# Decoder layer on eight cores: where the mask's addend, two rows of Wo's sum and the context's values are worked out

## What was changed

The addend of the mask (with `idb` and `rank`) moves from ahead of step 0 into step 9. Of Wo's eight rows the last two are rounded and summed by VectorE, in steps 5 and 9; GpSimd lifts two rows in the steps instead of four, ScalarE sums five in the steps instead of seven. The steps of the first two pairs of heads get two fillers instead of one. The values of the context are projected in two halves of 128 columns, one product in each of 16 steps, where one product of 256 columns stood in every second step; steps with a product have no filler.

```diff
 def context_product(step):
...
-    at = step - (TOTAL_AT + 2)
-    if 0 <= at < KC:
-        return 1, at
-    at -= KC
-    return (2, at // 2) if 0 <= at < 2 * KC and at % 2 == 0 else None
+    group, k = divmod(step - (TOTAL_AT + 2), KC)
+    return (1 + group, k) if 0 <= group < CTX_GROUPS - 1 else None
...
-LIFTS_HEAD, LIFT_STEPS = 4, (1, 3, 5, 7)
-SUM_STEPS, TOTAL_AT = (2, 4, 7, 10, 13, 16, 19), 22
+MASK_AT = 9
+ROWS_DVE, ROWS_DVE_AT = 2, (5, 9)
+LIFTS_HEAD, LIFT_STEPS = 4, (1, 5)
+SUM_STEPS, TOTAL_AT = (2, 6, 10, 14, 18), 22
...
-CTX_AT, CTX_END = TOTAL_AT - KC, TOTAL_AT + 2 + 3 * KC
+CTX_AT, CTX_GROUPS = TOTAL_AT - KC, 4
+CTX_END = TOTAL_AT + 2 + (CTX_GROUPS - 1) * KC
...
-                    mm = pe.matmul(psC[:, 2 * C:2 * C + KV], cf[:, k].rearrange("p a c -> p (a c)"), wv[:, k, :],
+                    half = slice((i - 2) * KV // 2, (i - 1) * KV // 2)
+                    mm = pe.matmul(psC[:, 2 * C + half.start:2 * C + half.stop], cf[:, k].rearrange("p a c -> p (a c)"), wv[:, k, half],
                                    start=(k == 0), stop=(k == KC - 1))
...
                 if h < 2:
-                    fill(1, spare)
+                    fill(2, spare)
...
-                    pe.wait_ge(summed_o, ROWS_O)
+                    pe.wait_ge(summed_act, ROWS_O - ROWS_DVE)
+                    pe.wait_ge(summed_dve, ROWS_DVE)
...
+            def sum_row(j):
+                dve.wait_ge(nat_o_in[j], 16)
+                round_row(dve, nat_o[j], step_o[:, j:j + 1]).then_inc(rounded_dve, 1)
+                dve.wait_ge(rounded_dve, j - (ROWS_O - ROWS_DVE) + 1)
+                dve.tensor_reduce(wsum_o[:, 1 + j:2 + j], nat_o[j], AX.X, ALU.add, apply_absolute_value=True).then_inc(summed_dve, 1)
...
             for w in range(FIRST):
                 maxima(w)
-            dve.wait_ge(mask_in, 16)
-            dve.tensor_scalar(mb[:], mk[:], -MASKED, MASKED, ALU.mult, ALU.add)
-            dve.tensor_copy(idb[:], idf[:]).then_inc(fixed, 1)
-            for e in range(E):
-                dve.memset(rank[:, e:e + 1], float(E - e))
             for step in range(STEPS):
...
+                if step == MASK_AT:
+                    dve.wait_ge(mask_in, 16)
+                    dve.tensor_scalar(mb[:], mk[:], -MASKED, MASKED, ALU.mult, ALU.add)
+                    dve.tensor_copy(idb[:], idf[:]).then_inc(fixed, 1)
+                    for e in range(E):
+                        dve.memset(rank[:, e:e + 1], float(E - e))
+                if step in ROWS_DVE_AT:
+                    sum_row(ROWS_O - ROWS_DVE + ROWS_DVE_AT.index(step))
```

More of the change, by code:

```diff
@@ L939, in attend_and_finish @@
         done = [sem(f"done{i}") for i in range(RAW_RING)]
-        wo_total, lifted, summed_o, wo_scaled = (sem(n) for n in ("wo_total", "lifted", "summed_o", "wo_scaled"))
+        wo_total, lifted, summed_act, wo_scaled = (sem(n) for n in ("wo_total", "lifted", "summed_act", "wo_scaled"))
+        rounded_dve, summed_dve = sem("rounded_dve"), sem("summed_dve")
         ctx_in, whole_in, ctx_full = sem("ctx_in"), sem("whole_in"), sem("ctx_full")
@@ L1162, in project_context @@
                 else:
-                    mm = pe.matmul(psC[:, 2 * C:2 * C + KV], cf[:, k].rearrange("p a c -> p (a c)"), wv[:, k, :],
+                    half = slice((i - 2) * KV // 2, (i - 1) * KV // 2)
+                    mm = pe.matmul(psC[:, 2 * C + half.start:2 * C + half.stop], cf[:, k].rearrange("p a c -> p (a c)"), wv[:, k, half],
                                    start=(k == 0), stop=(k == KC - 1))
-                if (i, k) == (2, KC - 1):
+                if (i, k) == (CTX_GROUPS - 1, KC - 1):
                     mm.then_inc(ctx_full, 1)
@@ L1449, in sum_wo @@
                 if j >= 2:
-                    act.wait_ge(summed_o, j - 1)
-                act.activation(junk[:, j % 2, :], nat_o[j], ACT.Abs, bias=fall_o[:, j:j + 1], accum_out=wsum_o[:, 1 + j:2 + j]).then_inc(summed_o, 1)
+                    act.wait_ge(summed_act, j - 1)
+                act.activation(junk[:, j % 2, :], nat_o[j], ACT.Abs, bias=fall_o[:, j:j + 1], accum_out=wsum_o[:, 1 + j:2 + j]).then_inc(summed_act, 1)
             def scale_piece(i):
```

## The computation

```python
def _weight_quant(w):                      # for Wq, Wk, Wv, Wo of the self attention
    scale = 1.0 / jnp.clip(jnp.mean(jnp.abs(w)), 1e-05, None)
    q = jnp.clip(jnp.round(w * scale), -1.0, 1.0) / scale
    ...
def _bitlinear(x, w):                      # activations rounded to 8 bits, weights to -1, 0, 1
    return jnp.einsum('...i,oi->...o', _act_quant(x), _weight_quant(w))

x = x + _L0_attn_ref(_layernorm(x), ln_w, ln_b, Wq, Wk, Wv, Wo)     # 32 heads, 8 groups, rotary, softmax
x = x + _L0_xattn_ref(_layernorm(x), ctx, ctx, w_q, w_k, w_v, w_out, mask)
    # key = ctx @ w_k.T; value = ctx @ w_v.T  (64 rows of context, 256 columns)
    # scores = where(mask, scores, finfo.min); softmax; @ value; @ w_out.T
x = x + _L0_ffn_ref(_layernorm(x), route_w, A, Bw)                  # one expert of 8, rank 16
```

## Baseline

| what | value |
|---|---|
| median of three runs | 248.88 us |
| the profiled execution, its own time | 249.22 us |
| its span, slowest core (core 1) | 246.7 us |
| spans of all eight cores | 241.4 to 246.7 us |
| mean granted clock, core 1 and core 4 | 0.965 and 1.000 |
| busy share of TensorE, VectorE, ScalarE, GpSimd | 86%, 78%, 61%, 56% |

### Profiler output for the unedited kernel

How to read it: one execution, slowest core, us unless ns; L and a number is a source line. 1 busy time by engine, 2 the same in 40 slices (tenths; PEclk the granted TensorE clock), 3 DMA queues, 4 the chain that set the end, 5 groups by cost and what they waited for, 6 DMA issues and landing times.

```text
span 246.7 us, 5545 instructions; the slowest of 8 cores (241.4 to 246.7 us)
## 1 busy us (share of the span) xinstructions
PE 213.0 (86%) x2184; PEld 138.8 (56%) x2184; DVE 192.5 (78%) x387; ACT 150.2 (61%) x243; POOL 138.6 (56%) x186
## 2 busy tenths in 40 slices
PE   5504999999759879999999988699989999999983
PEld 2103757343433446767676657448989885665551
DVE  0799968999677668999988899687977545585864
ACT  2153988663666989979887978754456554233120
POOL 0073735555899899455667687233889839003130
PEclk9999999999995877999999999999999999999999
DMA  6899999500789520334243059691000000000004
GB/s 151 302 317 331 316 319 319 193 0 0 191 208 305 154 88 5 89 97 164 85 127 113 25 137 320 234 288 49 1 3 3 3 0 0 3 0 4 0 0 171
DMA packets 11613, 31.56 MB, mean 128 GB/s; under 512 B 4162, under 2 KB 4546, under 8 KB 10948
## 3 DMA queue, kind: packets, MB, share of 16 engines
q1 hardware_dynamic: 11008, 31.07, 40.6%
q10 hardware_dynamic: 580, 0.14, 0.3%
HBM read 30.14 MB, written 1.05 MB: 126 GB/s over the span
## 4 chain that ended last, share of the span: by engine, by line
PE 44%; DVE 15%; ACT 7%; issue 3%; DMA 3%; SPq 1%; DVEq 0%; ACTq 0%
PE a_psO L1194 10%; PE a_psM L1194 5%; DVE a_lo L1693 4%; PE a_psM L1102 4%; PE a_psS L1130 3%; DMA a_mk<-mask 3%; PE a_psM L1220 3%; ACT a_pt L1440 2%; PE a_psC L1194 2%; ACT a_junk L1451 2%; DVE a_nm L1689 2%; PE a_psO L108 1%; PE a_psS L1265 1%; DVE a_pt L1741 1%; PE a_psO L1147 1%
## 5 line engine op out<-in xcount | busy, mean ns | idle before, releaser
L1623 POOL TENSOR_TENSOR a_lo<-a_pt 128x512 f16<-128x512 f32 x40 | 44.0, 1120 | 18.4 <-ACT a_pt L1440 17.9
L1689 DVE TENSOR_REDUCE a_nm<-a_psM 128x1 f16<-128x512 f32 x60 | 39.9, 688 | 9.3 <-PE a_psM L1102 8.8
L1440 ACT ACTIVATE a_pt<-a_psS 128x512 f32<-128x512 f32 x64 | 36.9, 591 | 10.9 <-PE a_psS L1130 10.4
L1102 PE MATMUL a_psM<-a_st 96*128 96x512 f16 x60 | 24.4, 418 | 3.9 <-DVE a_nm L1689 3.3
L1130 PE MATMUL a_psS<-a_st 97*128 97x512 f16 x64 | 25.8, 403 | 2.2 <-ACT a_pt L1440 1.4
L1147 PE MATMUL a_psO<-heads,a_lo 128*128 128x33 f16 x256 | 25.4, 178 | 1.7 <-issue 1.7
L1145 PE MATMUL a_psO<-heads,a_pt 128*128 128x33 f16 x256 | 25.7, 179 | 0.3 <-DVE xt L1701 0.3
L1145 PEld LDWEIGHTS a_psO<-heads,a_pt 128*128 128x128 bf16 x256 | 22.1, 98 | 7.0 <-issue 2.4
L1146 PE MATMUL a_psO<-heads,a_pt 128*128 128x32 f16 x256 | 25.4, 178 | 0.0
L1146 PEld LDWEIGHTS a_psO<-heads,a_pt 128*128 128x128 bf16 x256 | 21.0, 98 | 4.3 <-issue 0.5
L1147 PEld LDWEIGHTS a_psO<-heads,a_lo 128*128 128x128 f16 x256 | 20.7, 96 | 0.0
(11 more groups left out here) (303 smaller groups left out, 658.9 us busy)
## 6 DMA issues: line engine op xcount, KB each, us to landing
p_raw_q<-wqT SPq DMA_DIRECT2D x8, 512.0 KB, 23.2
a_raw<-woT SPq DMA_DIRECT2D x8, 512.0 KB, 3.6
xt<-x SPq DMA_DIRECT2D x4, 512.0 KB, 8.9
Wo<-wo_nat SPq DMA_DIRECT2D x4, 512.0 KB, 21.7
a_raw<-wq SPq DMA_DIRECT2D x4, 512.0 KB, 5.5
a_pt<-wout SPq DMA_DIRECT2D x4, 512.0 KB, 8.0
a_raw<-wout SPq DMA_DIRECT2D x3, 512.0 KB, 11.4
p_nat_k<-wk_nat SPq DMA_DIRECT2D x1, 1024.0 KB, 12.8
```

What stands on the lines that cost most here:

```text
L1102: pe.matmul(bank[:], st[0:96, g % ST_RING, 1 + pr, t * P:(t + 1) * P], st[0:96, g % ST_RING, 0, :], start=True, stop=True).then_inc(m_full, 1)
L1440: act.activation(pt[:, h % 3, c, :], psS[step % 2][:], ACT.Exp).then_inc(s_free, 1)
L1623: ins = pool.tensor_tensor(lo[:, h % 3, c, :], pt[:, h % 3, c, :], pt_hi[h % 3][:, c, :], ALU.subtract)
L1689: dve.tensor_reduce(nm[:, g % 2, t, pr:pr + 1], bank_of(w)[0][:], AX.X, ALU.max, negate=True).then_inc(m_free, 1)
```

## On the chip

New time over old: 0.9954, so close to no change.

The changed kernel takes 247.97 us (median of 20 runs, 247.08 to 249.12) where the kernel before took 249.0 us (20 runs): a ratio of 0.9954, with an interval from 0.9939 to 0.997. It is faster by 1.0 us. The profiled execution took 247.58 us, its slowest core (core 2) spans 245.8 us.

A forecast was written before the change was run, and what follows sets the result against it. Bounds: the mask's transfer and addend to about 72 us, full ScalarE and GpSimd to step 22, then TensorE. Gains of 5.5 less 2 us were put at some 3 us: 245.8 us, range 242.5 to 249.2 us.

The forecast's parts named there:

- two roundings and sums of a row and the addend: VectorE, steps 5 and 9: roundings and sums 4 us in all, plus the addend; most fits, 2 us come back as loss.
- its way to the slower side: Lumps in steps 5 and 9 stall the maxima, TensorE idles, its clock falls longer: about 250 us; chance of slower 0.14.
- ScalarE's two sums: ScalarE loses two sums of 1.13 us, about 2.3 us, in the stretch that it bounds.
- The addend's move: Up to about 72 us: takes mb, two small jobs and an idle mask wait from the chain, 1.5 to 2 us together.
- The values' halves: A half takes 0.26 to 0.53 us; one in each step with no filler beside it saves perhaps 0.5 us.
- The clock: Fewer gaps in TensorE's work leave fewer stretches at the lower clock, for about 1 us.

## Afterwards

### Why the prediction was right on the side and wrong on the size

The prediction said 245.8 us, a gain of about 3 us (its own terms, 5.5 less 2, make 3.5); 1.0 us was measured, inside the range and a third of what was forecast. The side is in part luck. Up to step 19 the change loses 2.3 us; what makes up for it lies mostly where the prediction had no term, in a stop of TensorE near 152 us and in 0.6 us outside the cores' spans.

**The main cause of what was missing is one lump on VectorE.** The prediction counted two roundings and sums of a row and the addend as added work on VectorE and put the time that they hold TensorE up at 2 us. That term was mis-sized: from step 3 to step 19 the kernel takes 4.2 us more than before. The addend and the second row stand in the same step, so VectorE was away from the maxima for 3.9 us (mean of the cores) in one piece; TensorE waited 1.3 to 3.0 us for the maxima on all eight cores, and behind that wait its granted clock fell for a while on six of them (0.57 in the mean of the stretch from 92 to 96 us on core 6). With nothing but the addend moved four steps on, to step 13, the kernel took 245.67 us; with the rows put back to GpSimd and ScalarE it took 245.8 us. So the meeting of the two costs 2.3 us. The prediction named such lumps as its way to the slower side, but its sum did not price the meeting of addend and row by itself. That VectorE had room was read from 84 to 92 us on core 1 (2.51 and 2.39 of 4 us busy); the stretches on both sides of it were fuller, 3.02 us from 80 to 84 us and 3.96 us from 92 to 96 us.

**ScalarE's two sums.** The two rows taken off ScalarE were to give back about 2.3 us. The work went, the time didn't follow. With the addend out of the way the kernel takes as long with the two rows on VectorE (245.67 us) as the changed kernel with both rows back on GpSimd and ScalarE (245.8 us). ScalarE was full in the stretch from 84 to 88 us before (core 1); after it was busy for 1.72 of 4 us there (core 2) and waited for TensorE, and VectorE was full instead.

**The addend's move** off the head of the steps was to give 1.5 to 2 us. Right where it acts: 14.7 us before and 12.8 us after up to step 3. Not kept: with this part alone the kernel took 248.74 us, ratio 0.9983 (0.9955 to 1.001). One half of the loss is a wait: step 8 needs the transfer of the next group's maxima, which now stands among the weights' transfers, and with this part alone TensorE waited up to 2.9 us for it. The prediction didn't look for the next wait in line. The other half goes behind step 19, 0.6 us of it in the stop of TensorE near 152 us that is told of below (1.9 us in the mean of the cores, 1.3 before); why that stop is longer then is not shown.

**The values' halves, "perhaps 0.5 us".** A half takes 0.32 us, in the forecast bounds of 0.26 to 0.53 us. Steps 19 to 51 are shorter by 0.4 us with this part alone, but not in the changed kernel with the rows put back (37.8 us, before 37.7), so this saving is not firm. That part alone took 248.07 us, ratio 0.9975 (0.9945 to 1.0005), which isn't told apart from before; its 0.6 us outside the cores' spans is, and is no part of what was forecast.

**The clock.** Fewer gaps in TensorE's work were to give back about 1 us. The opposite came: between 60 and 110 us a core spends 8.9 us at half clock in the mean, 5.9 us before. The half clock near 75 us went on the six cores that had it, and came back between 81 and 98 us, where the two new waits stand (for the transfer and for the lump). Over the whole span the mean granted clock of the eight cores is 0.983 before and 0.980 after.

**The second filler** had no term. With one filler instead of two the changed kernel took 250.27 us, 2.3 us more, ratio to before 1.0057. Most of that lies some 70 us behind the fillers, where TensorE stops between two matmuls: for 0.6 to 1.7 us in the kernel before (mean of the cores 1.3), 0.6 to 3.5 us with one filler (1.8), and 0.9 us or less in the changed kernel (0.3). The stop moves through the program by as many matmuls as are put in ahead of it, and TensorE goes on 2.2 to 2.7 us after a packet of instructions starts. The Trainium skill, in "Runtime: NRT & Kernel Launch", section "Instruction fetch mechanics", says that an engine's code is streamed in blocks of 16 KiB by a DMA queue of its own, and that crossing a block's border is mostly hidden. The packet of 0.02 MB in these traces agrees; hidden it isn't here, where matmuls start some 0.03 us apart. That TensorE waits there for this packet is inferred, from the fixed place and the steady 2.2 us or more between the packet and the next matmul. Full DMA engines don't explain the longest stop: on core 7 with one filler it lasted 3.45 us, and they were busy for 62% of the microsecond ahead of the packet and 22% of the one behind its start. Why the stop is shorter at its new place is not shown: in the traces with two fillers the packet comes earlier against the stop, but fillers put elsewhere weren't tried.

So without the lump the four parts gain about 3 us, a good part of it by the place of the stop, which nobody aimed at; the lump takes 2.3 us of that back. In the mean span of the cores it takes all but 0.1 us: 244.5 us before, 242.3 us with the addend in step 13, 244.4 us with it in step 9.

### What to carry to other kernels

Work moved to an engine with idle time is priced first by the longest single piece that it puts ahead of what the pacing engine waits for, and only then by its total: here the same two pieces cost 2.3 us more in one step than in two. When an early wait is taken away, look in the trace for what the same engine waits for next (here a small transfer among large ones) before counting the whole of it. And where TensorE stops between two matmuls with all operands there, see whether the stop keeps its count of instructions from kernel to kernel; a few instructions more or less ahead of it then change the time far from where they stand.

### What the runs showed of the hardware

A stop of TensorE of 0.3 to 3.5 us that goes with a place in its program. It shifted from 22 to 30 to 38 matmuls from the end of a weighing with eight and sixteen matmuls put in before it, and ended 2.2 to 2.7 us after the start of a 0.02 MB packet of instructions.

A small copy on VectorE has no fixed price: the 128x128 cast of the identity took 0.21 to 1.08 us on the eight cores of the changed kernel, and rounding a row of 128x1024 f32 0.92 to 1.58 us.
